# A graph network's kernel: the hidden state transposed on VectorE and through DRAM, in place of TensorE

**Profile.** How to read it: one execution, slowest core, us unless ns; L and a number is a source line. 1 busy time by engine, 2 the same in 40 slices (tenths; PEclk the granted TensorE clock), 3 DMA queues, 4 the chain that set the end, 5 groups by cost and what they waited for, 6 DMA issues and landing times.

```text
span 1285.9 us, 11637 instructions
## 1 busy us (share of the span) xinstructions
PE 1273.3 (99%) x3774; PEld 576.8 (45%) x3774; DVE 1032.0 (80%) x1682; ACT 685.4 (53%) x1015; POOL 32.4 (3%) x36
## 2 busy tenths in 40 slices
PE   8999999999999999999999999999999999999998
PEld 5444444444444444444444444444444444444444
DVE  7465666752796979798979889798979797997996
ACT  6656565300464646555645556465556464564663
POOL 0000000000000000000000000000000000000000
PEclk9999999999999999999999999999999999999999
DMA  9888889846637335333633443454326334533100
GB/s 307 309 309 306 301 304 308 307 148 237 228 135 234 124 129 164 131 134 118 215 139 115 162 170 113 145 164 147 119 111 220 128 127 145 182 120 142 65 17 9
DMA packets 65366, 224.58 MB, mean 175 GB/s; under 512 B 6480, under 2 KB 16144, under 8 KB 57104
## 3 DMA queue, kind: packets, MB, share of 16 engines
q1 hardware_dynamic: 59360, 218.73, 48.9%
q10 hardware_dynamic: 5936, 5.03, 1.2%
HBM read 219.44 MB, written 4.29 MB: 174 GB/s over the span
## 4 chain that ended last, share of the span: by engine, by line
PE 94%; DVE 3%; DMA 2%; issue 1%; ACT 0%; ACTq 0%; POOL 0%; DVEq 0%; POOLq 0%; PEldq 0%
PE bank L646 51%; PE bank L550 15%; PE bank L576 14%; PE bank L634 3%; PE bank L670 3%; PE bank L681 2%; PE bank L676 1%; DMA ring<-in_adjT 1%; PE bank L683 1%; DVE work L1103 1%; DVE vecs L1104 1%; PE bank L538 1%; PE bank L558 0%; DMA big<-guard_scratch 0%; DVE big L1390 0%
## 5 line engine op out<-in xcount | busy, mean ns | idle before, releaser
L646 PE MATMUL bank<-big,h 128*128 128x512 f32 x1536 | 693.0, 593 | 2.1 <-DVE big L1390 0.9
L937 ACT ACTIVATE big<-big,vecs 128x512 f32<-128x512 f32 x768 | 496.2, 712 | 288.8 <-DVE big L1382 238.5
L1390 DVE TENSOR_TENSOR big<-big 128x1536 f32<-128x1536 f32 x256 | 447.4, 1748 | 17.3 <-ACT big L937 17.3
L646 PEld LDWEIGHTS bank<-big,h 128*128 128x128 f32 x1536 | 290.7, 190 | 372.0 <-issue 363.3
L1382 DVE TENSOR_SCALAR big<-big,caps 128x512 f32<-128x512 f32 x768 | 332.5, 486 | 9.1 <-ACTq L929 8.6
L576 PE MATMUL bank<-ring,h 128*128 128x512 f32 x484 | 239.2, 593 | 0.9 <-ACT sup L888 0.9
L550 PE MATMUL bank<-ring,S 128*128 128x512 f32 x512 | 221.8, 593 | 1.9 <-DMA ring<-in_adjT 1.9
L821 ACT ACTIVATE big<-ring 128x1024 fp8e4<-128x1024 f32 x128 | 131.1, 1053 | 50.7 <-DMA ring<-in_adjT 48.8
L550 PEld LDWEIGHTS bank<-ring,S 128*128 128x128 f32 x512 | 96.4, 190 | 120.7 <-issue 114.8
L576 PEld LDWEIGHTS bank<-ring,h 128*128 128x128 f32 x484 | 90.5, 190 | 109.7 <-issue 109.7
L945 ACT ACTIVATE S<-bank,small 128x512 f32<-128x512 f32 x30 | 19.0, 684 | 126.4 <-PE bank L681 126.4
(11 more groups left out here) (178 smaller groups left out, 407.3 us busy)
## 6 DMA issues: line engine op xcount, KB each, us to landing
ring<-in_adjT SPq DMA_DIRECT2D x249, 512.0 KB, 4.8
big<-in_adjT SPq DMA_DIRECT2D x64, 1024.0 KB, 4.6
big<-rden_scratch SPq DMA_DIRECT2D x8, 768.0 KB, 11.3
big<-guard_scratch SPq DMA_DIRECT2D x7, 768.0 KB, 8.4
big<-in_adjT SPq DMA_DIRECT2D x7, 512.0 KB, 7.1
x_scratch<-work ACTq DMA_DIRECT2D x8, 256.0 KB, 5.3
big<-x_scratch SPq DMA_DIRECT2D x8, 256.0 KB, 4.2
out<-big ACTq DMA_DIRECT2D x7, 256.0 KB, 5.1
```

The costliest lines, as they stand in the source:

```text
L646: last = nc.tensor.matmul(bank[k][:, :], h[:, it, :], wgt[:, T % RING, k, :], start=(it == 0), stop=(it == NT - 1))
L937: nc.scalar.activation(expo[:, T % 2, k, :], args[:, T % 2, k, :], ACT.Exp, bias=scores[:, it, k:k + 1]).then_inc(e_ready, 1)
L1390: nc.vector.tensor_tensor(wgt[:, T % RING, :, :], expo[:, T % 2, :, :], edges[:, None, :].to_broadcast([P, HEADS, CH]), ALU.mult).then_inc ...
```

**Starting point.**

| | before |
|---|---|
| time, median of 3 runs | 1287.0 us (1285.27 to 1287.06) |
| profiled execution | 1287.68 us, span 1285.9 us |
| TensorE (PE) busy | 1273.3 us, 99% |
| VectorE (DVE) busy | 1032.0 us, 80% |
| ScalarE (ACT) busy | 685.4 us, 53% |
| chain that ended last | PE 94%, DVE 3%, DMA 2%, issue 1% |
| transposes of h (L691) | 32, 272 ns each by their records |
| DMA | 224.58 MB, mean 175 GB/s |

**Computes.**

```python
h = relu(layernorm(x));  x = x + relu(adj @ (h @ W0) + b0)
h = relu(layernorm(x))                       # the h of this study
A = adj without its diagonal d
sup = A @ h
edge_out = gru(sup, h)                       # gates r, z, n from Wih @ sup and Whh @ h
for k in range(3):                           # three attention heads
    e = leaky_relu(concat(hp, hm) @ a[k])    # hp, hm: sums of h @ W[k] over edges > 0, < 0
    head[k] = (softmax(where(A > 0, e, ...)) * A) @ (h @ W[k])
node_out = gru(mean(head), h)
x = x + d * edge_out + d * node_out
```

**Patch.** TensorE no longer transposes h, and ScalarE no longer copies it. VectorE's transpose turns squares of 32 x 32, each in its place, and does so for all eight chunks while TensorE forms the first sums. The turned squares lie in three places that are free then (`wsum`, `sup0` and a part of `S`). Twelve stores write them to DRAM in whole rows (512 bytes for a single chunk, 3,072 bytes for six). VectorE and ScalarE wait for the stores before they write `wsum` and `sup0` again. At tiles 12 to 15 of each chunk SyncE issues four loads a tile, each of 32 partitions x 4 pieces of 128 bytes, which put the squares where the full transpose has them.

```diff
+TURNS = ((6, 7), (7, 8), (0, 6))
...
+        hT_dram = nc.dram_tensor("hT_scratch", (P // BLOCK, P, NC, P), F32)
...
+        squares = [place.rearrange("p (b c x) -> p b c x", b=P // BLOCK, x=P) for place in
+                   (wsum[:, :, :].rearrange("p t c -> p (t c)")[:, 0:CH], sup0, S[:, 2 * QT:NT, :].rearrange("p t j -> p (t j)"))]
...
@@ SyncE, beside the loads of the fill
+            def store_squares():
+                for i, (first, end) in enumerate(TURNS):
+                    sp.wait_ge(h_turned, sum(b - a for a, b in TURNS[:i + 1]))
+                    for b in range(P // BLOCK):
+                        sp.dma_start(hT_dram[b, :, first:end, :], squares[i][:, b, :, :]).then_inc(h_stored, 16)
+
             for G in range(RING1, before_w + RING1):
+                if G - RING1 == (FILL_Z + FILL_U) // GRP1:
+                    store_squares()
                 sp.wait_ge(s_used, G - RING1 + 1)
                 load_s(G)
...
@@ SyncE, main loop
+                if 12 <= it < 12 + P // BLOCK:
+                    if c >= 2:
+                        sp.wait_ge(diff_ready, 2 * c - 2)
+                    part = slice((it - 12) * BLOCK, (it - 11) * BLOCK)
+                    for a in range(P // BLOCK):
+                        sp.dma_start(hTc[c % 2][part, :].rearrange("d (q a j) -> d q a j", q=QT, j=BLOCK)[:, :, a, :],
+                                     hT_dram[it - 12, a * BLOCK:(a + 1) * BLOCK, c, :].rearrange("r (q j) -> r q j", q=QT)).then_inc(hT_in, 16)
...
@@ TensorE
-            def transpose_h(c):
-                if c == 0:
-                    pe.wait_ge(rows_ready, 1)
-                else:
-                    pe.wait_ge(pre_ready, 2 * c)
-                for q in range(QT):
-                    last = nc.tensor.transpose(bank[IN_N][:, q * P:(q + 1) * P], h[:, c * QT + q, :], ident[:, :])
-                last.then_inc(hT_done, 1)
...
-                if it == 15:
-                    transpose_h(c)
                 if it == edge_at(c):
                     if c > 0:
                         pe.wait_ge(ot_ready, c)
-                    pe.wait_ge(hT_ready, c + 1)
+                    pe.wait_ge(hT_in, (c + 1) * (P // BLOCK) ** 2 * 16)
                     hidden(0, c)
...
@@ ScalarE
             def take_support(c):
                 act.wait_ge(sup_done, c + 1)
+                if c == 0:
+                    act.wait_ge(h_stored, len(TURNS) * (P // BLOCK) * 16)
...
-            def take_hT(c):
-                act.wait_ge(hT_done, c + 1)
-                if c >= 2:
-                    act.wait_ge(diff_ready, 2 * c - 2)
-                nc.scalar.copy(hTc[c % 2], bank[IN_N][:, :]).then_inc(hT_ready, 1)
...
-                if it == 20:
-                    take_hT(c)
...
@@ VectorE, behind the pieces of the projections and ahead of the first turned sums
+            def turn_h():
+
+                for to, (first, end) in zip(squares, TURNS):
+                    for c in range(first, end):
+                        nc.vector.transpose(to[:, :, c - first, :].rearrange("p b (q j) -> p b q j", j=BLOCK),
+                                            h[:, c * QT:(c + 1) * QT, :].rearrange("p q (b j) -> p b q j", j=BLOCK)).then_inc(h_turned, 1)
+
+            turn_h()
...
@@ VectorE, ahead of the windows' weights
+                dve.wait_ge(h_stored, len(TURNS) * (P // BLOCK) * 16)
                 window_weights(0, pos, arg_ready, exp_ready, w_pos_ready)
```

More of the change, by code:

```diff
@@ L325, in build @@
         h_ready = sem("h_ready")
-        hT_done = sem("hT_done")
-        hT_ready = sem("hT_ready")
+        h_turned, h_stored, hT_in = sem("h_turned"), sem("h_stored"), sem("hT_in")
         u_ready = sem("u_ready")
```

**Outcome.** The kernel needs nearly the same time, 0.26% less.

The changed kernel takes 1283.66 us (median of 17 runs, 1282.37 to 1286.83), the kernel before 1287.06 us (median of 17 runs beside them, 1285.27 to 1290.16). The ratio is 0.9974 with a 95% interval of 0.9968 to 0.9981: 3.4 us faster, where 3.3 us (1283.7 us) was forecast.

The account below looks back on a forecast made before the run. TensorE, busy 99% of the span and carrying 94% of the chain, was taken as the bound outside the sums. 1287.0 - 3.5 gave 1283.5 us, additions expected to fit idle time; predicted 1283.7 us, range 1281.8 to 1287.8.

Parts of the forecast that it names:

- main term: TensorE's stream in the main loop: removing four transposes a chunk saves 0.44 us each chunk, 3.5 us over eight chunks.
- ScalarE's copies: Eight copies out of the bank go from ScalarE; as ScalarE is not on the chain, no gain was counted.
- VectorE's work: Stage of the sums: eight added 128x512 transposes at 0.72 us, 5.8 us, fit into VectorE's 6.70 us idle gap.
- the landing of the stores: After the last squares near 268 us: last 1.6 MB lands in 8 to 10 us, 2 to 4 us to spare.
- the forecast way to a slower kernel: Stores land past 280.6 us and all lateness reaches the end; 8 us of it gives about 1291.5 us.
- A wait: At 288.76 us TensorE already waits 0.76 us for VectorE, so lateness of the stores would reach the end.
- The loads: Short loads, four issued in 1.9 us per tile, some 17 us ahead of TensorE's use; nothing should wait for them.
- A packet: DMA time of each 128-byte piece loaded: 42 ns, about 5.3 us of the 16 engines a chunk.

**Why the prediction was right, and which of its terms was off.**

**The main cause.** The four transposes of h in each chunk took 0.44 us of TensorE's stream, by the starts of the matmuls around them, and nothing hid them, because TensorE is busy 99% of the span and is the bound of the main loop. Eight chunks make 3.5 us. The change took them away and the kernel went from 1287.06 to 1283.66 us, 3.4 us. With the transposes alone put back on TensorE, and all the rest of the change in place, it took 1286.88 us: the gain was gone.

**The sum was right in its main term.** The prediction priced the transposes by the pitch, 391.31 to 391.75 us, and not by the records' 272 ns, which would have made 32 x 0.272 = 8.7 us. The records overlap (272 ns long, 0.11 us from one start to the next), so their durations can't be added up.

**ScalarE's copies were rightly left out.** The prediction said that the eight copies out of the bank are not on the chain. With a copy of the same size put back at the same tile the kernel took 1283.86 us, 0.2 us from the changed one. The old copies also waited for TensorE, which this one does not; the kernel with the transposes back, and neither copies nor that wait, took 1286.88 us beside 1287.26 us of the kernel before, which leaves them 0.4 us by the medians.

**VectorE's work did fit into its idle time, and with more room than was put.** The prediction took 0.72 us a transpose from the one that reads PSUM, 5.8 us in all. They ran from 261.03 to 265.88 us, 4.85 us or 0.61 us each from start to start. Their records are longer, 0.67 us in the median, and overlap: a record had been taken for a price here, as it had not for TensorE. VectorE still waited 1.99 us for the first sums.

The Trainium skill, page "VectorE: DVE Perf Modes", says in "The three transpose paths" that VectorE's transpose gives "32×32 blocks only", and in "Rules for kernel authors" that a 128×128 transpose should go to TensorE if a PSUM destination is acceptable. The kernel is built on the first: its squares are put in place through DRAM, with 12 stores and 128 loads. On what to choose the runs differ from the rule: by the starts in these traces TensorE was the quicker path, with 0.44 us a chunk against 0.61 us on VectorE, but the slower path on an idle engine won 3.4 us, as TensorE's time was the kernel's time.

**The term that was mis-sized: the landing of the stores.** The prediction put the last 1.6 MB at 8 to 10 us and the spare time before VectorE needs the places again at 2 to 4 us. That came from a 256 KB store that took 5.3 us to land, in the first layer, where the DMA was busy with other transfers (a share of 0.8 or more). With almost nothing else moving, the four stores of 1.57 MB took 7.1 us from the first issue at 266.65 us to the last landing at 273.8 us, at 393 to 396 GB/s in the full microseconds. VectorE went on at 279.79 us, so some 6 us were spare; about 1 us of the difference comes from VectorE's transposes, which took 4.85 us and not 5.8 us. This only made the forecast way to a slower kernel, by stores that land late, less likely than it looked. No run made the stores late, so what that would have cost is argued and not shown.

The Trainium skill, page "SBUF — State Buffer", section "The DMA setup-cost knee", fits a transfer by 2 us and its bytes over 436 GB/s; an estimate by that page for 1.57 MB as one transfer is 2 + 3.6 = 5.6 us. The four stores of the trace took longer, 7.1 us, and the measurement counts.

**A wait was read from the wrong queue.** The prediction said that before the change TensorE already waited 0.76 us for VectorE at 288.76 us. In the trace before, that is the idle time of the weight loads (PEld):

```profile
283.44 5.39 PE L576 MATMUL bank<-ring,h 128*128 128x512 f32 x12 [0.86 <-ACT sup L888]
...
288.76 11.33 PEld L634 LDWEIGHTS bank<-big,work 128*32 128x32 bf16 x213 [0.76 <-DVE work L1202]
```

Twelve products of 0.43 us pitch from 283.44 us fill the stream to 288.6 us, so the matmuls themselves lost some 0.2 us. No term of the sum came from this wait.

**The loads were in time, as forecast.** An issue of a short load took 0.43 us in the median, against the 0.48 us that was put. The loads landed in 3.5 us in the median and 7.3 us at most. In the second chunk the last was issued 12.5 us ahead of its use, less than the 17 us put for the whole batch but enough. They came closest to their use in the sixth chunk: the last was issued at 985.0 us, landed 3.4 us later and was used at 996.1 us, with 7.7 us to spare. From 340 to 1260 us TensorE's matmuls waited 0.8 us in all, none of it for a load (0.9 us before).

**A packet was priced too high.** The prediction put 42 ns of DMA time on each packet of the loads. The queue's share rose from 48.9% of 1285.9 us to 52.7% of 1280.6 us, but without any transposition, and with not a packet more than before, it was 51.0% of 1281.3 us. So the 20,160 packets that the change adds stand for the step from there: over 16 engines some 340 us, 17 ns each, the stores among them.

**Nothing that was added costs anything that these runs show.** With no transposition at all (the cells read h as it lies) the kernel took 1283.44 us, 0.2 us under the changed kernel. A cost of up to about 1 us would not stand out from the intervals of these times.

**What is not the change's.** The two traces differ by 5.3 us in their spans, 2 us more than the medians. Of that 0.8 us is there before the change acts (TensorE's first sums start at 261.52 us before and 260.73 us after), and 0.4 us more comes up to the first product of the main loop (337.8 and 336.6 us). With the transposes back on TensorE, with the copies back on ScalarE and without any transposition that product starts at 337.3, 337.8 and 337.4 us, in no order that the changes would give. The runs of a kernel scatter by more than this, from 1282.37 to 1286.83 us for the changed one.

**What to carry to other kernels.**

Where one engine is busy all the time, price what leaves it by the pitch of its stream and not by its records: here the pitch gave 3.5 us, the records would have given 8.7 us, and 3.4 us came off. A transpose that is costlier by itself is worth moving when it lands in idle time: VectorE's 4.85 us, 2 MB of stores and 128 short loads cost nothing that could be seen, and each was done some 2 to 8 us before somebody needed it. A landing time read where the DMA is busy with other transfers was too long a measure for one where it is nearly free: 8 to 10 us put, 7.1 us measured.

**What had not been expected of the hardware.**

VectorE's transpose of 128x512 took 0.61 us each in a run of eight from SBUF (4.85 us over eight), and 0.72 us as a single one from PSUM in the same trace. The records of the first two of the eight are 0.70 and 0.67 us long, and the second starts 0.63 us behind the first: they overlap, so a part of the difference is one of pitch and record. Whether the rest comes from PSUM is not shown.

Some other loads took longer to land than before: the rows from `rden_scratch` (768 KB) 13.3 us in the median against 11.3 us, and the 512 KB loads of the ring 4.9 against 4.8 us. The loads of 128-byte pieces are not the reason, as without any transposition, and so without them, the page has nearly the same:

```profile
q1 hardware_dynamic: 59360, 218.73, 51.0%
...
ring<-in_adjT SPq DMA_DIRECT2D x249, 512.0 KB, 4.9
...
big<-rden_scratch SPq DMA_DIRECT2D x8, 768.0 KB, 13.0
```

That queue moved the same 59,360 packets in 48.9% of 1285.9 us before the change. What made its work longer stays open.
